# Weights of the second layer loaded in pieces in other stages, first tiles loaded ahead of the constants, set-up work moved

**Trace summary.** One profiled execution on the slowest core, in us unless ns is written; L12 is line 12 of the kernel. 1 busy time (PEld: TensorE's weight loads), 2 busy tenths in 40 slices (PEclk: granted clock), 3 DMA queues, 4 the chain that ended last, 5 costly groups with the idle time before them and its releaser, 6 DMA issues. The chain is left out here.

```text
span 1314.5 us, 31241 instructions
## 1 busy us (share of the span) xinstructions
PE 1026.6 (78%) x10505; PEld 865.7 (66%) x10505; DVE 850.8 (65%) x3215; ACT 566.5 (43%) x1445; POOL 553.3 (42%) x874
## 2 busy tenths in 40 slices
PE   2777777777558787736958888657999999999991
PEld 1445445444257777636836666537999999999991
DVE  4688888886635555528959999964555555555543
ACT  1555555554124443411138777413444444444440
POOL 5244344331047777723414555303444444444430
PEclk9899999998569999975559999857999999999996
DMA  7211111100071111142200000000000000000015
GB/s 185 61 32 34 28 32 34 28 14 16 2 280 48 50 49 49 49 131 86 62 0 8 16 14 16 19 0 19 27 26 25 26 25 26 25 26 26 25 20 198
DMA packets 65821, 60.44 MB, mean 46 GB/s; under 512 B 16352, under 2 KB 53440, under 8 KB 65664
## 3 DMA queue, kind: packets, MB, share of 16 engines
q1 hardware_dynamic: 49296, 39.79, 9.7%
q0 software_dynamic: 9088, 18.63, 4.7%
q10 hardware_dynamic: 7280, 0.03, 0.3%
HBM read 42.82 MB, written 15.60 MB: 44 GB/s over the span
## 5 line engine op out<-in xcount | busy, mean ns | idle before, releaser
L764 PE MATMUL pm_f<-in_f,w_f 128*128 128x128 f32 x3408 | 414.0, 279 | 8.7 <-ACT in_f L786 7.5
L764 PEld LDWEIGHTS pm_f<-in_f,w_f 128*128 128x128 f32 x3408 | 398.5, 194 | 15.2 <-issue 13.3
L786 ACT ACTIVATE in_f<-pm_f,b_f 128x128 f32<-128x128 f32 x852 | 243.5, 369 | 373.6 <-PE pm_f L764 373.6
L811 DVE COPY w_f<-wts 128x512 f32 (+1 forms) x355 | 213.1, 603 | 127.5 <-issue 105.4
L740 POOL DMA_INDIRECT results<-y_f,dst x142 | 143.8, 1013 | 238.6 <-DVE y_f L819 221.7
L736 POOL DMA_INDIRECT xg_f<-normed,src x142 | 171.3, 1206 | 136.9 <-issue 39.9
L774 PE MATMUL pm_f<-w_f,in_f 128*128 128x128 f32 x1136 | 153.0, 279 | 1.0 <-DVE y_f L819 1.0
L774 PEld LDWEIGHTS pm_f<-w_f,in_f 128*128 128x128 f32 x1136 | 141.2, 195 | 1.3 <-ACT in_f L786 1.3
L819 DVE TENSOR_TENSOR y_f<-pm_f,b_f 128x128 f32<-128x128 f32 x142 | 40.7, 286 | 131.7 <-PE pm_f L774 129.8
L415 DVE TENSOR_REDUCE mx<-p 128x4 f32<-128x512 f32 x128 | 82.5, 686 | 56.6 <-PE p L505 56.5
L752 PE MATMUL pt_f<-cf,xg_f 128*128 128x128 f32 x142 | 43.1, 304 | 53.6 <-DMA xg_f<-normed,src 52.2
(11 more groups left out here) (245 smaller groups left out, 1939.1 us busy)
## 6 DMA issues: line engine op xcount, KB each, us to landing
wts<-in_L_ffn_W SPq DMA_DIRECT2D x8, 1024.0 KB, 13.9
wts<-in_L_ffn_W SPq DMA_DIRECT2D x2, 2048.0 KB, 8.7
wts<-in_L_ffn_W SPq DMA_DIRECT2D x16, 256.0 KB, 5.8
normed<-xn SPq DMA_DIRECT2D x64, 64.0 KB, 1.5
yg_b<-results SPq DMA_DIRECT2D x32, 128.0 KB, 2.0
wts<-results SPq DMA_DIRECT2D x8, 512.0 KB, 6.5
xg_f<-normed,src POOLq DMA_INDIRECT x142, 2.9
results<-y_f,dst POOLq DMA_INDIRECT x142, 2.3
```

The source lines that it names most:

```text
L764: last = mm(to, wb[n][:, k, c * F + f * P:c * F + (f + 1) * P], act_in[n][:, k, c * P:(c + 1) * P], start=c == 0, stop=c == chunks - 1)
L786: last = nc.scalar.activation(act_in[n + 1][:, k, f * P:(f + 1) * P], pmm[n][:, f * P:(f + 1) * P], fn, bias=bb[n][:, k, f:f + 1])
L811: v.tensor_copy(wb[n][:, k, :], frm)
```

**Starting point.**

| what | value |
|---|---|
| median of three runs | 1316.94 us |
| the profiled execution: time, span | 1316.3 us, 1314.5 us |
| busy: PE, VectorE, ScalarE, GpSimd | 78%, 65%, 43%, 42% of the span |
| granted TensorE clock, mean | 0.896 |
| GB/s in slice 12 of 40 (first experts open) | 280 |
| GB/s in slices 18 to 20 (combining block opens in 18) | 131, 86, 62 |
| first memset of the attention block begins | 10.74 us |
| one issue of a tile's context or mask, SP queue | 0.43 us |
| first experts, output product of tile 0 and of tile 7 begins | 376.40 us, 398.45 us |
| the same some 60 tiles later, two in a row | 552.92 us, 555.59 us |

**Computes.**

```python
x = x + tanh(g_xattn[0]) * L0_xattn(layernorm(x), ctx, ctx, mask)  # 16 heads, softmax
x = x + tanh(g_ffn[0])   * L0_ffn(layernorm(x), Wg, W1, b1, W2, b2)  # top 2 of 8, relu, 128-512-128
x = x + tanh(g_xattn[1]) * L1_xattn(layernorm(x), ctx, ctx, ...)   # mLSTM cell, 8 heads, ln_scale
x = x + tanh(g_ffn[1])   * L1_ffn(layernorm(x), tokens, W1..b3)    # top 2 of 8, gelu, 128-512-512-128
```

**Patch.** Six things move. (1) The loads of tiles 0 and 1 are issued by ScalarE's queue at the start of the set-up block, ahead of its small weights; the later tiles stay with the SP queue in the attention block. (2) Tanh of the gates goes from the set-up block to the head of ScalarE's work in the attention block; VectorE waits for it at its first use. (3) The two lists `tile_of` and `row_of` are made by GpSimd at the end of the attention block. (4) `lnsc` is multiplied by its gate in the gate block. (5) Each piece of `w12` waits for `8 n + 3` transposed tiles of the first experts. (6) `w11` and `w13` are loaded in the second attention, one expert every third tile.

```diff
     s_w, s_small = sem(keep, "weights_in"), sem(keep, "small_in")
+    mk = sb(keep, "mk", [P, 2, P], I32)
+    s_in = [sem(keep, f"tile_in{k}") for k in range(2)]
+    s_gt, s_t = sem(keep, "gates_in"), sem(keep, "tanh_done")
+
+    def load_tile(q, i):
+        q.dma_start(xs[:, i, :], x_d[i]).then_inc(s_in[i % 2], 16)
+        q.dma_start(cx[:, i, :], ctx_d[i]).then_inc(s_in[i % 2], 16)
+        q.dma_start(mk[:, i % 2, :], mask_d[i, 0]).then_inc(s_in[i % 2], 16)
...
             @block.scalar
             def _(act):
+                for i in range(2):
+                    load_tile(act, i)
...
-                act.wait_ge(s_gt, 4 * 16)
-                nc.scalar.activation(gts[:], gts[:], ACT.Tanh).then_inc(s_t, 1)
...
                 g.memset(half[:], -0.5)
-                g.wait_ge(s_c, 32)
-                g.tensor_copy(tile_of[:], cf[:, CF_J:CF_J + NT].unsqueeze(2).broadcast_to([P, NT, HB]))
-                g.tensor_copy(row_of[:], cf[:, CF_IOTA:CF_IOTA + P].unsqueeze(2).broadcast_to([P, P, HB]))
...
-                v.wait_ge(s_t, 1)
-                v.tensor_scalar(lnsc[:], lnsc[:], gts[:, 1:2], None, ALU.mult)
...
                 def load(i, k, h):
                     wait(sp, s["mask_bits"], i - 1)
-                    sp.dma_start(xs[:, bass.ds(i, 1), :], x_d[bass.ds(i, 1), :, :].rearrange("a s d -> s a d")).then_inc(s_in[k], 16)
...
+                    if i > 1:
+                        load_tile(sp, i)
...
                 skewed(B, [(2, keys), (-1, values), (-4, root2), (3, root1)])
+                g.tensor_copy(tile_of[:], cf[:, CF_J:CF_J + NT].unsqueeze(2).broadcast_to([P, NT, HB]))
+                g.tensor_copy(row_of[:], cf[:, CF_IOTA:CF_IOTA + P].unsqueeze(2).broadcast_to([P, P, HB]))
...
                     v.wait_ge(s["o_read"], i + 1)
+                    if i == 0:
+                        v.wait_ge(s_t, 1)
...
             def _(act):
+                act.wait_ge(s_gt, 4 * 16)
+                nc.scalar.activation(gts[:], gts[:], ACT.Tanh).then_inc(s_t, 1)
...
-                    for to, frm in loads:
+                    for n, (to, frm) in enumerate(loads):
+                        sp.wait_ge(s_t, 8 * n + 3)
                         sp.dma_start(to, frm).then_inc(s_ld, 16)
...
-                sp.dma_start(w11, w11_d.rearrange("e d f -> d e f")).then_inc(s["w_in"], 16)
-                for e in range(E):
-                    sp.dma_start(w13[:, e], w13_d[e].rearrange("(c p) d -> p c d", p=P)).then_inc(s["w_in"], 16)
-
                 def load(i, k, h):
...
-                sp.wait_ge(s["w_in"], 16 * (E + 1))
...
                 ch(v.memset(one[:], 1.0))
+                ch(v.tensor_scalar(lnsc[:], lnsc[:], gts[:, 1:2], None, ALU.mult))
...
-                skewed(B, [(-4, sp_xn(sp, o, 1))])
+                def weights(i, k, h):
+                    if i % 3 == 0 and i // 3 < E:
+                        e = i // 3
+                        sp.dma_start(w11[:, e], w11_d[e]).then_inc(s_w11, 16)
+                        sp.dma_start(w13[:, e], w13_d[e].rearrange("(c p) d -> p c d", p=P)).then_inc(s_w11, 16)
+                skewed(B, [(-4, sp_xn(sp, o, 1)), (-4, weights)])
                 for k in range(2):
                     sp.wait_ge(o["stored"][k], 16 * B // 2)
+                sp.wait_ge(s_w11, 2 * 16 * E)
```

More of the change, by code:

```diff
@@ L163, in build @@
         pb = ps(st, "pb")
-        s_c, s_gt, s_b = [sem(st, n) for n in ("const_in", "gates_in", "bias_in")]
-        s_bt, s_t = sem(st, "bias_turned"), sem(st, "tanh_done")
+        s_c, s_b = sem(st, "const_in"), sem(st, "bias_in")
+        s_bt = sem(st, "bias_turned")
         with nc.Block() as block:
@@ L274, in scratch @@
             return wts[:, free_at[0] - words:free_at[0]]
-        mk = sb(st, "mk", [P, 2, P], I32)
         nz = sb(st, "nz", [P, 2, P])
@@ L308, in build @@
         s = {n: sem(st, n + "A") for n in names}
-        s_in = [sem(st, f"tile_in{k}") for k in range(2)]
         with nc.Block() as block:
@@ L315, in load @@
                     wait(sp, s["mask_bits"], i - 1)
-                    sp.dma_start(xs[:, bass.ds(i, 1), :], x_d[bass.ds(i, 1), :, :].rearrange("a s d -> s a d")).then_inc(s_in[k], 16)
-                    sp.dma_start(cx[:, bass.ds(i, 1), :], ctx_d[bass.ds(i, 1), :, :].rearrange("a s d -> s a d")).then_inc(s_in[k], 16)
-                    sp.dma_start(mk[:, k, :], mask_d[bass.ds(i, 1), :, :, :].rearrange("a b q k -> (a b q) k")).then_inc(s_in[k], 16)
+                    if i > 1:
+                        load_tile(sp, i)
                     if i == 4:
@@ L850, in build @@
         pT, pG = ps(st, "pT_b"), ps(st, "pG_b")
-        names = ("x_added", "norm_step", "var_ready", "rstd_ready", "xn_ready", "turned", "xT_ready", "gates_mm", "gates_read", "w_in")
+        names = ("x_added", "norm_step", "var_ready", "rstd_ready", "xn_ready", "turned", "xT_ready", "gates_mm", "gates_read")
         s = {n: sem(st, n + "_b") for n in names}
@@ L1046, in build @@
         pqk, po, pv = ps(st, "pqk_c", (P, NH1 * P), BF16), ps(st, "po_c"), ps(st, "pv_c")
+        s_w11 = sem(st, "weights_in_c")
         o = router_buffers(st, 1)
```

**Forecast.** The prediction took three places to be bound by transfers or by what a block's end waits for, not TensorE; gains of 19.5 + 1.6 + 4 = 25 us gave 1292 us, range 1284 to 1299.

**After the run.** Run time went down by 0.85%.

The changed kernel takes 1305.63 us, the median of five runs (1304.08 to 1307.99), against 1316.94 us before (five runs, 1313.96 to 1322.20), a ratio of 0.9915 with a 95% interval of 0.9894 to 0.9935. It is faster by 11.3 us, under 1%, where 25 us were forecast. The profiled execution took 1304.08 us with a span of 1302.3 us, 12.2 us shorter than the span before.

A forecast was written before the change was run, and what follows sets the result against it.

The forecast's parts named there:

- all three terms of the sum: Gains forecast at the start of the combining stage (19.5 us), the opening (1.6 us) and the first experts (4 us).
- VectorE's wait of 22.7 us for its first input of the combining stage: Start of combining stage: moving the 4 MB of weights ahead in the queue leaves some 3 us of wait, gaining 19.5.
- The first experts: First experts: spreading the 8 MB burst removes some 9 us of loss, pieces cost 5 us in all, net gain 4.
- the burst of eight 1 MB pieces of second-layer weights: First tiles of the first experts: some 9 us are lost beside the 8 MB burst, which spreading removes.
- the price of a spaced piece: First experts: each 1 MB piece may hold up a gather, half a microsecond to 1 us beyond GpSimd's slack.
- The opening: Start of kernel: tile 0 arrives early, its statistics begin near 13.3 us instead of 14.94, 1.6 us gained.
- the queue's end: Set-up block: ScalarE's queue gets six more issues of some 0.43 us and ends near 11.2 us instead of 8.63.
- The two lists that GpSimd makes at the end of the first attention: End of attention: the two list copies put off may show there by some tenths of a microsecond.
- The feared way to a slower kernel: First experts: every piece holds up two gathers by 3 us, 48 us lost, giving 1335 us; doubted, chance of slower 0.02.

**Why the prediction was wrong.**

The main cause of the gain is the move of the 4 MB of second-layer weights out of the head of the combining stage's queue: done alone, it makes the kernel 14.6 us faster, 1301.2 us. The rest of the change adds nothing to that: the whole change takes 1305.6 us. The direction was right; the size, 25 us forecast and 11.3 us measured, was wrong in all three terms of the sum.

**VectorE's wait of 22.7 us for its first input of the combining stage, taken as transfer: 19.5 us forecast, 14.9 us measured.** That the weights ahead in the queue held up this input was right. The failing step was to subtract issue and landing of one input, 3 us, from a wait counted since VectorE's last instruction. That wait began 5.6 us before the combining stage opened: the last expert results were still being scattered and the block was closing. Only 17.1 us lay behind the opening, and 2.2 us of them stay. VectorE still waits 7.7 us after the change.

**The first experts: 4 us gain forecast, none in the trace.** The forecast saw both sides, the burst of eight 1 MB pieces of second-layer weights that holds up the first gathers, and the spaced pieces that hold up later ones. The first, put at 9 us, was about right, though the rows named for it give only 6.4 us (3.0 us for the first gather, and 3.4 us in which tiles 0 to 7 were slower than two late tiles in a row): tile 4's result comes 8.6 us earlier. The failing step was the price of a spaced piece, half a microsecond to 1 us, with the premise that a piece lasts about as long as a gather: it lands a median 5.5 us after its issue, a gather 3.0. Seven later pieces took back all 8.6 us, 1.2 us each on the average but 3.7 and 4.2 us in the two steps where TensorE stood longest, 3.06 and 3.97 us for a gather. Behind these two stalls its granted clock was 0.54 for 3.6 us and 0.50 for 3.7 us. With the pieces moved to the second attention as well, the first experts take 199.9 us in place of 212.4 and the kernel 1291.8 us. So their transfers cost some 12 us there when they are spaced: 12.5 us by the traces, 13.8 us by the medians. One trace fixes this stretch to no better than some 4 us: with the 4 MB moved alone nothing in it differs from the kernel before, and it takes 208.6 us there against 212.3. Issued in one burst, with the rest of the change kept, the kernel takes 1301.5 us, 4.1 us less than with spacing, though the runs touch: spacing is no gain, and perhaps a loss.

**The opening: 1.6 us gain forecast, 0.3 us loss measured.** That ScalarE's queue would set the end of the set-up block was seen, and the queue's end was put near 11.2 us, adding six tile loads to the old 8.63 us. It ended at 12.93 us: six tile loads took 2.8 us and the seven small weights 9.4 us, where these had taken 7.9 us before. The step that failed is the assumption that the same small weights issue in the same time; why they took 1.5 us longer behind the tile loads is not shown. With them out of that block it closes by 8.0 us, tile 0 starts at 9.9 in place of 15.3 us, and the kernel takes 1298.9 us, 6.7 us less than with the change as it is.

**The two lists that GpSimd makes at the end of the first attention in place of the set-up: some tenths of cost forecast.** From the statistics of the last tile to routing the trace has 45.8 us before and 45.7 us after (280.3 to 326.1, 281.8 to 327.5), so they cost nothing that is seen. The other stretches, among them 1.0 us more in the first attention and 1.6 us more in the second routing and experts, were not forecast. The attention's is not there in the trace of the kernel with all 12 MB moved (15.6 to 326.6 us, 311.0), which has that stage unchanged, so it is put down to scatter. Not so the 1.6 us: the second routing and experts take 433.6 to 433.9 us in the traces of all five changed kernels, also in that with the 4 MB moved alone, against 432.0 us in the one trace before. Whether the moved weights cause it is open.

**The feared way to a slower kernel**, every piece of weights in the first experts holding up two gathers by 3 us, did not come: not 48 us but about 12 were lost to the pieces in all.

The Trainium skill, page "DMA: Bandwidth & Descriptors", section "Queues, rings and completion order", says that each transfer engine takes turns between the queues that have work, a packet at a time. The gather of the stall of 3.06 us, issued 0.35 us ahead of a piece, is consistent with it: it was used 5.4 us after its issue began, where gathers land a median 3.0 us after theirs. No run here shows the turns themselves.

**What to carry to other kernels.**

Before a wait is booked as a transfer's, split it at the opening of the block: what lies ahead of that is the end of the last stage and stays. Put large loads into a stage in which no engine waits for small transfers (12 MB beside the second attention cost nothing seen); spreading them over a stage whose pace hangs on gathers gives the quiet start back. When issues are put ahead in a queue, look at what else that queue must issue before the block can close. The two best variants, no pieces in the first experts (1291.8 us) and the small weights later (1298.9 us), were not run together.

**What the runs showed of the hardware.**

- Six loads of 4 KB of small weights, transposed on the way in, held the issuing queue for 0.6 to 2.7 us each, and a seventh for 0.46 us, against 0.40 to 0.46 us for a whole tile of 64 KB on the same queue; the seven took 7.9 us before the change and 9.4 us after.
- One stall of 3.06 us for a gather was followed by 3.6 us at a granted clock of 0.54, then 1.00 again. The tile's step was 6.2 us, where its neighbours took mostly 2.1 to 3, with eight products taking 1.92 in place of 1.13 us behind the stall. The kernel before has such a stretch too, 0.59 for 4.2 us behind a wait of 1.91 us, with the burst of weights long landed.
- From the issue of the last scatter to the opening of the next block 5.3 us pass in each of the kernels before (573.36 to 578.68) and after (574.75 to 580.05).
